# The ramp of a cross-attention kernel: first query products taken from the unnormalised input, only the first fold ahead of them, loads in smaller pieces

## What was changed

1. The first loads are cut: `X` pair 0 alone, the context of sample 0 alone, then the rest of the context, then `X` pair 1. The first block of parameters holds gamma, beta, bq, wq, wk; the matrix of the group mean is made with memsets.
2. Mean and variance of pair 0 alone are found in the ramp. They are spread over the partitions by three matmuls. Those of pair 1 are found during the attention: two instructions on VectorE before the copy of `wz`, a matmul after the products of units 0 and 1, three small instructions on VectorE, a matmul after the products of units 2 and 3, two on ScalarE and four on GpSimd.
3. The first two query products take `xg = X * gamma` (made on GpSimd) as input. Scale and bias in their copies carry the variance and the mean (`early_biases`).
4. The fold of the first head pair has its own semaphore and its own copies; the other three follow.
5. Of the idle matmuls in the ramp (`keep_clock`), 8 and 2 stay of 10, 2 and 6.
6. The rides 6 to 9 change places ("z" 4 comes first, then "qq" 4 to 6).

```diff
-PARTS0 = [0, OFF0["wq"][0], OFF0["wv"][0], WIDTH0]
+PARTS0 = [0, OFF0["wv"][0], WIDTH0]
@@ sync
-        sp.dma_start(X[:, :, :], dram["x_dram"].rearrange("(a s) l n -> (s l) a n", s=2)).then_inc(loaded_x, 16)
+        sp.dma_start(X[:, 0, :], x[:, 0, :]).then_inc(loaded_x[0], 16)
         for half in range(2):
-            sp.dma_start(cd[HALF[half], :, :], dram["ctx_dram"].rearrange("b l n -> l b n"))\
-                .then_inc(loaded_cd[half], 16)
-        last = slice(*PARTS0[2:4])
-        sp.dma_start(p0[:, last], dram["params0_dram"][:, last]).then_inc(loaded0[2], 16)
+            sp.dma_start(cd[HALF[half], 0, :], context[:, 0, :]).then_inc(loaded_cd[0][half], 16)
+        for half in range(2):
+            sp.dma_start(cd[HALF[half], 1:B, :], context[:, 1:B, :]).then_inc(loaded_cd[1][half], 16)
+        sp.dma_start(X[:, 1, :], x[:, 1, :]).then_inc(loaded_x[1], 16)
@@ gpsimd
+        nc.gpsimd.tensor_scalar(xg[:, :], X[:, 0, :], par0("gamma"), 1.0, ALU.mult, ALU.mult).then_inc(xg_ready, 1)
...
+            if g == 5:
+                normalise_x1()
@@ vector
+        def early_biases(v):
+            dve.wait_ge(early_folded, v + 1)
+            fold = early_fold[v]
+            nc.vector.tensor_tensor(early_const[:, v:v + 1], fold[:, 1:2], qq_bias[:, v:v + 1], ALU.add)\
+                .then_inc(early_bias_ready, 1)
+            dve.wait_ge(early_bias_ready, 2 * v + 1)
+            nc.vector.tensor_scalar(early_bias[:, v, :], mean_rstd[:, 0:2], fold[:, 0:1], early_const[:, v:v + 1],
+                                    ALU.mult, ALU.add).then_inc(early_bias_ready, 1)
+            dve.wait_ge(early_bias_ready, 2 * v + 2)
...
+        def moments1():
+            dve.wait_ge(loaded_x[1], 16)
+            nc.vector.bn_stats(stats[:, 1, :], X[:, 1, :]).then_inc(stats_done, 1)
+            dve.wait_ge(stats_done, 3)
+            nc.vector.bn_aggr(moments[:, 1, :], stats[:, 1, :]).then_inc(stats_done, 1)
+
+        def spread_of_1():
+            dve.wait_ge(gn_means, 2)
+            nc.vector.tensor_tensor(offset[:, 1:2], moments[:, 1, 0:1], block_mean1, ALU.subtract)\
+                .then_inc(gn_offsets, 1)
+            dve.wait_ge(gn_offsets, 4)
+            nc.vector.scalar_tensor_tensor(spread1[:, :], offset[:, 1:2], offset[:, 1:2], moments[:, 1, 1:2],
+                                           ALU.mult, ALU.add).then_inc(gn_offsets, 1)
+            nc.vector.tensor_tensor(mean1[:, :], moments[:, 1, 0:1], offset[:, 1:2], ALU.subtract)\
+                .then_inc(mean_kept, 1)
...
+        early_biases(0)
         take_qq(0)
+        early_biases(1)
         take_qq(1)
         row_max(0, 0)
...
         row_max(1, 1)
+        moments1()
         dve.wait_ge(z_folded, 1)
...
                     take_ride(b + 2)
+                if a == 0:
+                    spread_of_1()
                 invert_sums(b + 2, 0)
@@ tensor
-        shared.keep_clock(nc, misc[1], 10)
+        shared.keep_clock(nc, banks[6], 8)
...
+        pe.wait_ge(gn_offsets, 3)
+        pe.wait_ge(own_set, 3)
+        nc.tensor.matmul(sample_moments[:, :, 0:2], ones64[:, :], own[:, :, :], start=True, stop=True)
+        for s in range(2):
+            ins = nc.tensor.matmul(sample_moments[:, :, 2], block[:, :], own[:, :, s], start=s == 0, stop=s == 1)
+        ins.then_inc(gn_vars, 1)
...
-        shared.keep_clock(nc, misc[1], 6)
...
+        def early_product(v):
+            if v == 0:
+                pe.wait_ge(wqk0_ready, 2)
+                pe.wait_ge(qq_bias_ready, 2)
+                pe.wait_ge(xg_ready, 1)
+            else:
+                pe.wait_ge(wqk_ready, 2)
+                pe.wait_ge(mean_kept, 1)
+                pe.wait_ge(early_bias_ready, 2)
+            nc.tensor.matmul(early_fold[v], wqk[HALF[0], v, :, :], affine0[HALF[0]], start=True, stop=True)\
+                .then_inc(early_folded, 1)
+            if v == 1:
+                pe.wait_ge(early_bias_ready, 4)
+            for s, bank in enumerate(early_banks[v]):
+                ins = nc.tensor.matmul(bank[:, 0:C], wqk[HALF[s], v, :, :], xg[HALF[s], :], start=True, stop=True)
             ins.then_inc(qq_full, 1)
...
             attend(a)
             attend(b)
+            if a == 0:
+                pe.wait_ge(stats_done, 4)
+                pe.wait_ge(ride_taken, 4)
+                nc.tensor.matmul(block_mean1, block[:, :], moments[:, 1, 0:1], start=True, stop=True)\
+                    .then_inc(gn_means, 1)
+            if a == 2:
+                pe.wait_ge(gn_offsets, 5)
+                pe.wait_ge(ride_taken, 6)
+                nc.tensor.matmul(block_var1, block[:, :], spread1[:, :], start=True, stop=True).then_inc(gn_vars, 1)
```

More of the change, by code:

```diff
@@ L260, in attention @@
     HALF_PAIRS = [(h, copy) for h in range(2) for copy in range(2)]
+    block = sb("block", [P, P])
+    ones64 = sb("ones64", [P, P])
     stats = sb("stats", [P, PAIRS, 6])
@@ L264, in attention @@
     offset = sb("offset", [P, PAIRS])
-    spread = sb("spread_sq", [P, PAIRS])
-    rstd = sb("gn_rstd_sb", [P, PAIRS])
+    own = sb("own_moments", [P, 2, 2])
+    spread1 = sb("spread1", [P, 1])
+    mean1 = sb("mean1", [P, 1])
+    rstd = sb("gn_rstd_sb", [P, 3])
+    rstd1 = sb("gn_rstd1", [P, 1])
+    mean_rstd = sb("mean_rstd", [P, 3])
+    early_const = sb("early_const", [P, 2])
+    early_bias = sb("early_bias", [P, 2, 2])
+    xg = sb("xg", [P, C])
     gn_scale = sb("gn_scale", [P, PAIRS])
-    shift_neg = sb("shift_neg", [P, PAIRS])
+    shift_neg = sb("shift_neg", [P, 1])
     gn_shift = sb("gn_shift", [P, PAIRS])
@@ L286, in attention @@
     misc = [banks[7], banks[5]]
-    block_mean, block_var = misc[0][:, 0:PAIRS], misc[0][:, PAIRS:2 * PAIRS]
-    qk_fold = [b[:, 0:HP * CC].rearrange("p (v c) -> p v c", v=HP) for b in unit_banks[0]]
-    bias_fold = banks[2][:, 0:2 * HP].rearrange("p (v h) -> p v h", h=2)
+    block_mean = banks[4][:, 0:1]
+    sample_moments = banks[4][:, 2:8].rearrange("p (k s) -> p k s", s=3)
+    block_mean1, block_var1 = banks[7][:, 0:1], banks[7][:, 1:2]
+    qk_fold0 = [b[:, 0:CC] for b in unit_banks[0]]
+    qk_fold = [b[:, 0:HP * CC].rearrange("p (v c) -> p v c", v=HP) for b in unit_banks[1]]
+    bias_fold = banks[6][:, 0:2 * HP].rearrange("p (v h) -> p v h", h=2)
+    early_fold = [banks[6][:, 2 * HP:2 * HP + 2], banks[4][:, 8:10]]
+    early_banks = [[banks[7], banks[5]], [banks[4], banks[6]]]
     z_fold = [b[:, 0:HP * CC].rearrange("p (v c) -> p v c", v=HP) for b in unit_banks[2]]
@@ L303, in shape3 @@
         return bank[:, :].rearrange("p (a n) -> p a n", a=2)
-    loaded_x = sem("loaded_x")
-    loaded0 = [sem(f"loaded0_part{part}") for part in range(3)]
-    loaded_cd = [sem("loaded_cd0"), sem("loaded_cd1")]
+    loaded_x = [sem("loaded_x0"), sem("loaded_x1")]
+    loaded0 = [sem(f"loaded0_part{part}") for part in range(2)]
+    loaded_cd = [[sem(f"loaded_cd{half}{rest}") for half in range(2)] for rest in ("first", "rest")]
+    blocks_set = sem("blocks_set")
+    own_set = sem("own_set")
+    xg_ready = sem("xg_ready")
+    early_folded = sem("early_folded")
+    early_bias_ready = sem("early_bias_ready")
+    mean_kept = sem("mean_kept")
+    wqk0_ready = sem("wqk0_ready")
     loaded_params = sem("loaded_params")
@@ L383, in gpsimd, with normalise_x1 @@
     def gpsimd(pool):
-        pool.wait_ge(loaded0[2], 16)
-        nc.gpsimd.tensor_copy(ident[:, :], par0("ident")).then_inc(ident_copied, 1)
+        pool.wait_ge(loaded0[0], 16)
+        pool.wait_ge(loaded_x[0], 16)
+        nc.gpsimd.tensor_scalar(xg[:, :], X[:, 0, :], par0("gamma"), 1.0, ALU.mult, ALU.mult).then_inc(xg_ready, 1)
+        pool.wait_ge(gn_rstd, 1)
+        pool.wait_ge(mean_kept, 1)
+        nc.gpsimd.tensor_scalar(gn_scale[:, 0:1], rstd[:, 2:3], par0("gamma"), 1.0, ALU.mult, ALU.mult)\
+            .then_inc(gn_affine, 1)
+        nc.gpsimd.tensor_scalar(gn_shift[:, 0:1], mean_rstd[:, 2:3], par0("gamma"), par0("beta"), ALU.mult, ALU.add)\
+            .then_inc(gn_affine, 1)
+        pool.wait_ge(gn_affine, 2)
+        nc.gpsimd.tensor_scalar(xn[:, 0, :], X[:, 0, :], gn_scale[:, 0:1], gn_shift[:, 0:1], ALU.mult, ALU.add)\
+            .then_inc(xn_ready, 1)
+        pool.wait_ge(loaded0[1], 16)
+        nc.gpsimd.tensor_copy(ident[:, :], par0("ident")).then_inc(ident_copied, 1)
+        def normalise_x1():
+            pool.wait_ge(gn_rstd, 2)
+            nc.gpsimd.tensor_scalar(gn_scale[:, 1:2], rstd1[:, :], par0("gamma"), 1.0, ALU.mult, ALU.mult)\
+                .then_inc(gn_affine, 1)
+            pool.wait_ge(gn_affine, 3)
+            pool.wait_ge(mean_kept, 2)
+            nc.gpsimd.tensor_tensor(shift_neg[:, :], mean1[:, :], gn_scale[:, 1:2], ALU.mult).then_inc(gn_affine, 1)
+            pool.wait_ge(gn_affine, 4)
+            nc.gpsimd.tensor_scalar(gn_shift[:, 1:2], shift_neg[:, :], -1.0, par0("beta"), ALU.mult, ALU.add)\
+                .then_inc(gn_affine, 1)
+            pool.wait_ge(gn_affine, 5)
```

(79 more changed lines are left out.)

51 lines of the change are left out of this document (16 added, 35 removed).

## What the kernel has to compute

```python
mu = jnp.mean(input, axis=(1, 2), keepdims=True)
var = jnp.var(input, axis=(1, 2), keepdims=True)
xn = (input - mu) * jax.lax.rsqrt(var + EPS)
xn = xn * gamma[None, :, None] + beta[None, :, None]
q = jnp.einsum('oc,ncs->nos', Wq, xn) + bq[None, :, None]
kv = jnp.einsum('od,nds->nos', Wkv, context) + bkv[None, :, None]
...
att = jax.nn.softmax(jnp.einsum('nhqc,nhkc->nhqk', q * scale, k * scale), axis=-1)
y = jnp.einsum('nhqk,nhkc->nhqc', att, v)
...
out = jnp.einsum('co,nos->ncs', Wo, y) + bo[None, :, None]
return input + out
```

## Where the time went without the edit

| | before |
|---|---|
| measured, median of 3 | 123.93 us (123.88 to 124.03) |
| the profiled execution's own time | 123.15 us |
| span of its slowest core (core 5) | 121.4 us (the eight cores: 118.1 to 121.4) |
| TensorE matmul busy | 106.3 us, 88% |
| VectorE busy | 87.7 us, 72% |
| ScalarE busy | 64.4 us, 53% |
| GpSimd busy | 49.2 us, 41% |
| chain that ended last, by engine | PE 49%, DVE 23%, issue 9%, ACT 7%, POOL 5%, DMA 5% |

### One profiled run, no edit

The page is one execution under the profiler, slowest core; times in us unless marked ns, Lnnn a source line. Parts: engine busy times, 40 slices in busy tenths (PEclk is TensorE's granted clock), DMA queues, the critical chain, the costliest instruction groups (busy, mean ns, idle before and its releaser), DMA issues.

```text
span 121.4 us, 2625 instructions; the slowest of 8 cores (118.1 to 121.4 us)
## 1 busy us (share of the span) xinstructions
PE 106.3 (88%) x924; PEld 74.9 (62%) x924; DVE 87.7 (72%) x220; ACT 64.4 (53%) x206; POOL 49.2 (41%) x103
## 2 busy tenths in 40 slices
PE   6989979699999999999787979999998999776990
PEld 2355867376747675766444448577586797445880
DVE  0346989387897969797954675937999999368632
ACT  4022779669597978798693241153631163315530
POOL 0001275537466666757484000333788972000000
PEclk9999999999999999999999999999999999998599
DMA  1975699870000000000000000000000000000002
GB/s 52 216 210 80 114 360 298 304 307 8 0 0 5 0 3 5 0 0 5 3 0 0 5 0 0 0 0 0 3 0 0 5 0 0 0 0 0 0 0 86
DMA packets 1980, 6.28 MB, mean 52 GB/s; under 512 B 432, under 2 KB 1584, under 8 KB 1840
## 3 DMA queue, kind: packets, MB, share of 16 engines
q1 hardware_dynamic: 1680, 5.79, 16.7%
q10 hardware_dynamic: 288, 0.33, 1.6%
HBM read 5.86 MB, written 0.26 MB: 50 GB/s over the span
## 4 chain that ended last, share of the span: by engine, by line
PE 49%; DVE 23%; issue 9%; ACT 7%; POOL 5%; DMA 5%; ACTq 0%; DVEq 0%
PE bank L763 12%; PE bank L746 6%; POOL probs L394 5%; DMA params_sb<-params_dram 5%; ACT probs L577 4%; PE bank L717 4%; PE bank L1241 4%; PE bank L1326 3%; DVE neg_max L463 3%; DVE s L1051 3%; PE bank L240 3%; PE bank L142 2%; DVE xj L980 2%; PE bank L1402 2%; PE bank L1409 2%
## 5 line engine op out<-in xcount | busy, mean ns | idle before, releaser
L394 POOL TENSOR_SCALAR probs<-probs,recip 128x256 f32<-128x256 f32 x64 | 29.6, 478 | 23.1 <-DVE recip L469 22.9
L577 ACT ACTIVATE probs<-bank,neg_max 128x256 f32<-128x256 f32 x64 | 29.8, 495 | 4.0 <-DVE neg_max L463 4.0
L717 PE MATMUL bank<-cd,qq 64*128 64x256 f32 x128 | 23.4, 384 | 0.3 <-ACT qq L585 0.2
L463 DVE TENSOR_REDUCE neg_max<-bank 128x2 f32<-128x512 f32 x32 | 21.0, 680 | 2.2 <-PE bank L717 1.2
L763 PE MATMUL bank<-pT,z 128*64 128x256 f32 x128 | 16.7, 389 | 1.4 <-issue 0.9
L717 PEld LDWEIGHTS bank<-cd,qq 64*128 64x128 f32 x128 | 16.4, 187 | 1.5 <-ACT qq L585 0.6
L494 DVE COPY pT<-bank 128x512 f32<-128x512 f32 x16 | 11.0, 688 | 8.6 <-PE bank L746 8.4
L746 PE MATMUL bank<-ident,probs 64*128 64x64 f32 x256 | 13.0, 229 | 4.3 <-POOL probs L394 4.2
L746 PEld LDWEIGHTS bank<-ident,probs 64*128 64x128 f32 x256 | 10.6, 138 | 9.0 <-POOL probs L394 4.8
L577 ACT ACTIVATION_READ_ACCUMULATOR probs<-bank,neg_max 128x1 f32 x64 | 14.5, 226 | 0.0
L950 POOL TENSOR_TENSOR rs<-r,s 128x256 f32<-128x256 f32 x15 | 11.5, 772 | 5.7 <-ACT r L1164 2.7
(11 more groups left out here) (141 smaller groups left out, 171.1 us busy)
## 6 DMA issues: line engine op xcount, KB each, us to landing
params_sb<-params_dram SPq DMA_DIRECT2D x1, 4272.0 KB, 19.1
cd<-ctx_dram SPq DMA_DIRECT2D x2, 256.0 KB, 6.8
params_sb<-params_dram SPq DMA_DIRECT2D x1, 322.5 KB, 7.0
params_sb<-params_dram ACTq DMA_DIRECT2D x1, 260.0 KB, 5.6
X<-x_dram SPq DMA_DIRECT2D x1, 256.0 KB, 3.5
out_dram<-X SPq DMA_DIRECT2D x2, 128.0 KB, 1.7
params_sb<-params_dram ACTq DMA_DIRECT2D x1, 65.0 KB, 3.3
state_sb<-state_dram SPq DMA_DIRECT2D x1, 32.0 KB, 3.0
```

The source lines that it names most:

```text
L394: nc.gpsimd.tensor_scalar(row, row, recip[:, s, n:n + 1], 1.0, ALU.mult, ALU.mult)\
L463: nc.vector.tensor_reduce(neg_max[:, s, 2 * h:2 * h + 2], shape3(scores(g, h)), mybir.AxisListType.X, ALU.max, negate=True).then_inc(max_r ...
L577: nc.scalar.activation(probs[:, s, h, q, :], scores(g, h)[:, q * C:(q + 1) * C], ACT.Exp, bias=neg_max[:, s, n:n + 1], accum_out=sums[:, s ...
L717: ins = nc.tensor.matmul(scores(g, h)[:, q * C:(q + 1) * C], qq[HALF[h], m, v, q * P:(q + 1) * P], cd[HALF[h], m, :], start=True, stop=True)
```

## A guess before measuring

The prediction took the kernel as bound by a chain through all engines, with TensorE nearly always on it behind the start. Its terms, -0.2 + 0.55 + 0.3 + 0.2 + 0.3 = +1.15, taken as +0.9, gave 124.8 us, range 123.5 to 125.7.

## Measured

Slower: a run takes 3.6% more time than it did.

| | before | changed |
|---|---|---|
| measured, median | 123.91 us (123.84 to 124.03, 4 runs) | 127.36 us (127.19 to 127.57, 4 runs) |
| the profiled execution's own time | 123.15 us | 127.57 us |
| spans of the eight cores | 118.1 to 121.4 us | 122.6 to 125.8 us |

The kernel became slower: the ratio is 1.0364, with a 95% interval of 1.0309 to 1.0419. Some executions take longer because a pair of cores, or the cores of one die, show a lower granted clock (near 0.82 from end to end in the plainest cases, most often in the kernels with more idle matmuls, once in the kernel before); ratios and intervals leave these executions out, the ranges in brackets hold them.

A forecast was written before the change was run, and what follows sets the result against it.

The forecast's parts named there:

- The first score starts near 11.0 us, a gain of 0 to 0.4: Ramp: first query product near 8.6 us against 9.76, first score near 11.0 against 11.09; gain likeliest 0.2 us.
- The second product waits for VectorE: Ramp: second query product waits for `early_biases(1)`, run by VectorE only after copying the first product; near 10.4 us.
- Moments, mean and variance cost 1.35 us on VectorE and TensorE: Attention, pair 1: moments +0.55 us before the `wz` copy, mean matmul +0.3, three VectorE operations +0.2, variance matmul +0.3.
- GpSimd's four instructions: Attention: GpSimd's instructions for pair 1; the forecast's sum has no term for them.
- Some of it will fall into gaps: Whole sum: part of the +1.15 us falls into gaps, so +0.9 us was taken.
- VectorE's 0.2 us: Attention: VectorE waits for the mean matmul with three operations of 0.16 us ahead of the next reciprocal and copy: +0.2.

## Review

### Why the prediction was wrong

It said slower, and that held, but by 0.9 us with 125.7 us as the upper bound; the kernel takes 127.36 us, 3.45 us more than before. The main cause is TensorE's clock in the ramp: with 8 and 2 idle matmuls in place of 10, 2 and 6, every core runs its first scores at 1.2 and not 2.4 GHz (0.63 us for a score matmul, 0.38 before). The ramp's end, the first row maximum, moves from 12.15 to 14.95 us in the median of the cores, 2.8 us. The second cause is the statistics of the second pair in the attention, 2.2 us on a core that nothing else disturbs.

- **"The first score starts near 11.0 us, a gain of 0 to 0.4": this step failed.** I priced every instruction of the new ramp with durations of the old one, taken at full clock, and put the removed idle matmuls at nothing. The first product did start near the forecast 8.6 us on four cores (8.28 to 8.75), but at 9.8 to 10.7 us on the other four, three of which stayed at the lower clock until past 16 us. From there to the first row maximum seven cores took 5.68 us. With 10, 2 and 6 idle matmuls in the changed kernel all eight took 3.66 us, so the clock costs 2.0 us there. On core 2 the second product came at 11.14 us (forecast 10.4) and the first score at 12.16, on the slowest core at 13.58. The kernel before with only its idle matmuls reduced showed the same fault by itself: its ramp ended at 13.95 instead of 12.15 us. At full clock the forecast would have held by my estimate: 8.42 us for the first product plus 3.66 is 12.1 us, where the old ramp ended. No run shows it, as the idle matmuls that hold the clock also hold the first product to 10.0 us in the median, and the ramp then ends at 13.6 us.
- **"The second product waits for VectorE": right.** TensorE waited 0.85 us there, and 0.58 us with the clock held. The stretch from first product to first row maximum was 2.50 us in the kernel before and is 3.66 at full clock now. The early start of the first product buys nothing, because the second stands behind copy, bias and product.
- **"Moments, mean and variance cost 1.35 us on VectorE and TensorE": right, at 1.2 us.** Beside a core without any statistics of the second pair, row maxima come 0.55 us later behind the moments (forecast 0.55), another 0.31 behind the mean matmul and VectorE's three instructions (forecast 0.3 and 0.2), and another 0.36 behind the variance matmul (forecast 0.3).
- **GpSimd's four instructions were put at nothing: this term failed too.** Three on 128x1 tiles took 0.19 to 0.27 us each, the normalisation 0.55, and the next query product waited 0.69 us for them. With these alone taken out the shortest attention fell by 1.0 us, to 54.7; without all of the statistics it fell to 53.4 us, as before the change.
- **"Some of it will fall into gaps": wrong for the sum.** Only VectorE's 0.2 us found room. Of the 2.2 us that the statistics cost up to unit 8, all is still there at unit 15.
- **Why 3.45 us and not 5.0.** The attention of the kernel before had losses of its own: on four cores TensorE stood still in one place near 22 us (0.93 us on the slowest core, with nothing shown that it waited for), on two others the clock fell. The changed kernel doesn't have these, and so the medians of the attention differ by 1.4 and not 2.2 us, and those of the spans by 2.8 + 1.4 = 4.2. The slowest cores of the two profiled executions (121.4 and 125.8 us) differ by 3.3 us in the ramp, 1.1 in the attention and nothing behind it, as both have a late fall of the clock; that is 4.4 us, like the times of these two executions, 123.15 and 127.57 us. The medians differ by 3.45 us because the profiled execution of the kernel before was 0.8 us shorter than its median, and that of the changed kernel 0.2 us longer.
- **What the times don't show.** With the idle matmuls put back alone the kernel took 127.22 us, and without the statistics alone 127.33 (on a chip where the kernel before took 124.38). With both undone, and four idle matmuls more, it took 123.81 us in two executions of four, beside 123.72 for the kernel before; on another chip the shortest of five took 127.26 us beside 124.13. So the two causes are shown on the marks of single cores, and the way in which they add up to the slowest core stays open.

The Trainium skill (TensorE: Matmul & The Clock Gate, section "Why this matters for your kernels") says that idle gaps between bursts of matmuls bring the clock down. The traces of core 2 don't show it that way. From 4 to 8 us TensorE stood idle 0.54 us in the changed kernel, 0.29 us at most at a time, and its clock fell (granted 0.50 from 8 to 14 us); in the kernel before it stood idle 1.34 us, up to 0.72 us at a time, and the clock stayed up (granted 1.00). From 6 to 8 us the changed kernel ran 54 instructions there, most of them on 64x64 or 2-column tiles. The measurement decides: here the idle time of TensorE didn't tell which ramp kept its clock.

### What to carry to other kernels

Idle matmuls that look like waste in a ramp are part of its timing: whoever shortens or reorders a ramp counts them as a term of the sum, and checks a matmul of known size behind them for its length, on every core. Work moved out of a short serial ramp into a dense pipeline isn't hidden because each engine has a low busy share; three 128x1 instructions on the engine that a product waits for took 0.72 us together, more than the 0.55 us of the 128x256 tile behind them. And where one fault sets the slowest core and another stands behind it, undoing one alone can show next to nothing in the time: compare the marks of single cores.

### What the runs showed of the hardware

- The granted clock of a stretch can read 1.00 at the lower level: core 3 of the changed kernel shows 1.00 from 8 to 14 us with score matmuls of 0.63 us. A record seems to be there only where the level changes.
- The first statistics, which wait for the first load, start at 4.0 us in the median of the cores in one set (3.6 to 4.7) and at 4.95 us in another, on another chip (4.0 to 5.5), for the same kernel. The ramp ended at 14.95 and at 16.2 us there. That the late landing brings the low clock isn't shown: a core with its statistics at 3.78 us stayed low, one with 4.70 us didn't.
- In the changed kernel with 10, 2 and 6 idle matmuls the level held in the ramp and fell later, at 18 to 24 or 66 to 72 us, on six of eight cores; in the kernel before, with as many, on two. These six cores took 56.6 to 57.2 us for the attention, the one with neither a fall nor an unexplained wait 55.9.
- In the kernel before TensorE stood still near 22 us for 0.19 to 1.20 us on four cores (1, 2, 5 and 6) with nothing in the profile that it waited for; on the cores of the changed kernel it didn't.
